# Gated cross attention on one core: another order of the opening, contiguous chunks, last batch in column halves

### What does this kernel compute?

```python
# x (32, 128, 512), memory (32, 128, 256), W_mem (512, 256), W_gate (512, 1024)
memory_proj = einsum('bme,de->bmd', memory, W_mem)
scores = einsum('bnd,bmd->bnm', x, memory_proj) / sqrt(512)
attn = softmax(scores)
memory_context = einsum('bnm,bmd->bnd', attn, memory_proj)
gate = sigmoid(einsum('bnf,df->bnd', concat([x, memory_context]), W_gate) + b_gate)
fused = x + gate * memory_context
out = fused * rsqrt(mean(fused ** 2, axis=-1) + 1e-6) * norm_w
```

### Which lines change?

The opening on TensorE becomes: first q (the first three chunks issue products as soon as their operand is there), gate of x of batch 0, the first chunk of the folded weights, scores, the other three chunks, transposes, then a with the gate of x of batch 1 around it. Loads and splits on SyncE, ScalarE and VectorE follow that order; GpSimd takes the first remainder of the transposed memory. The chunks of x, W_mem and W_gate are contiguous in memory, and x transposed lies chunk by chunk on chip. The warm-up has 8 matmuls in place of 12. The last batch goes through gate, context and the chain behind them in two halves of 256 columns, in banks of its own, and its second half is stored from ScalarE's queue.

```diff
-WARM_UP = 12
+WARM_UP = 8
...
-        xt_hi, xt_lo = sb("xt_hi", [P, 2, GB, DC, S], F32R), sb("xt_lo", [P, 2, GB, DC, S], F32R)
+        xt_hi, xt_lo = sb("xt_hi", [P, 2, DC, GB, S], F32R), sb("xt_lo", [P, 2, DC, GB, S], F32R)
...
-                sp.dma_start(xt_raw[:, p], x_t[g]).then_inc(ld_xt[p], 16)
+                sp.dma_start(xt_raw[:, p], x_t[g].rearrange("c p b s -> p c b s")).then_inc(ld_xt[p], 16)
...
-                sp.dma_start(w_raw[:, c, :], w_mem[:, c, :]).then_inc(ld_first[c], 16)
-                sp.dma_start(xt_raw[:, 0, :, c, :], x_t[0][:, :, c, :]).then_inc(ld_first[c], 16)
-            load_mt(0)
+                sp.dma_start(w_raw[:, c, :], w_mem[c]).then_inc(ld_w[c], 16)
+                sp.dma_start(xt_raw[:, 0, c], x_t[0][c]).then_inc(ld_x0[c], 16)
             for c in range(DC):
-                sp.dma_start(wc_raw[:, c, :], w_gate_t[:, DC + c, :]).then_inc(ld_wc[c], 16)
+                sp.dma_start(wx_raw[:, c, :], w_gate_t[c]).then_inc(ld_wx[c], 16)
+                if c == 1:
+                    load_mt(0)
+            for c in range(DC):
+                sp.dma_start(wc_raw[:, c, :], w_gate_t[DC + c]).then_inc(ld_wc[c], 16)
             load_m(0)
-            for c in range(DC):
-                sp.dma_start(wx_raw[:, c, :], w_gate_t[:, c, :]).then_inc(ld_wx[c], 16)
             sp.dma_start(wt_raw[:, :, :], w_mem_t).then_inc(ld_wt, 16)
             load_xt(1, 1)
-            sp.wait_ge(mt_lo_done, 1)
+            sp.wait_ge(mt0_lo_done, 1)
...
-            for h, cols in enumerate(HALVES):
-                sp.wait_ge(out_done, B + h)
-                sp.dma_start(out[NG - 1][:, GB - 1, cols], result[:, GB - 1, cols]).then_inc(stored[GB - 1], 16)
+            sp.wait_ge(out_done, B)
+            sp.dma_start(out[NG - 1][:, GB - 1, HALVES[0]], result[:, GB - 1, HALVES[0]]).then_inc(stored[GB - 1], 16)
...
+            pool.wait_ge(mt_hi_done, 1)
+            pool.tensor_tensor(mt[:, :, :, 1, :], mt_raw[:, :, :, :], mt[:, :, :, 0, :].bitcast(F32),
+                               ALU.subtract).then_inc(mt0_lo_done, 1)
...
+            pool.wait_ge(last_sq_done, 1)
+            pool.tensor_tensor(last_inv[:, :], last_sq[:, :], power[:, :], ALU.pow).then_inc(last_rms_done, 1)
...
+            def tanh_half(h, cols):
+                act.wait_ge(z_done, B + h)
+                act.activation(row[:, 1, cols], row[:, 1, cols], ACT.Tanh, scale=0.5).then_inc(tanh_done, 1)
+            def square_half(h, cols):
+                act.wait_ge(fused_done, B + h)
+                act.activation(squares[:, 1, cols], row[:, 1, cols], ACT.Square, scale=SCALE,
+                               accum_out=half_sq[:, h:h + 1]).then_inc(sq_done, 1)
...
-                act.wait_ge(ld_first[c], 32)
+                act.wait_ge(ld_w[c], 16)
                 hi(w_hi[:, c, :], w_raw[:, c, :]).then_inc(w_hi_done, 1)
-                hi(xt_hi[:, 0, :, c, :], xt_raw[:, 0, :, c, :]).then_inc(xt_hi_done, 1)
-            split_mt(0, reuse=False)
+                act.wait_ge(ld_x0[c], 16)
+                hi(xt_hi[:, 0, c], xt_raw[:, 0, c]).then_inc(xt_hi_done, 1)
+            for c in range(DC):
+                act.wait_ge(ld_wx[c], 16)
+                hi(wx_hi[:, c, :], wx_raw[:, c, :]).then_inc(wx_hi_done, 1)
+                if c == 1:
+                    split_mt(0, reuse=False)
             for c in range(DC):
                 act.wait_ge(ld_wc[c], 16)
                 hi(wc_hi[:, c, :], wc_raw[:, c, :]).then_inc(wc_hi_done, 1)
                 if c == 0:
                     split_q(0)
             split_m(0, reuse=False)
-            for c in range(DC):
-                act.wait_ge(ld_wx[c], 16)
-                hi(wx_hi[:, c, :], wx_raw[:, c, :]).then_inc(wx_hi_done, 1)
-                if c == 1:
-                    softmax(0)
+            softmax(0)
...
-            square(NG - 1, GB - 1)
+            for h, cols in enumerate(HALVES):
+                tanh_half(h, cols)
+            for h, cols in enumerate(HALVES):
+                square_half(h, cols)
+            act.wait_ge(out_done, B + 1)
+            act.dma_start(out[NG - 1][:, GB - 1, HALVES[1]], result[:, GB - 1, HALVES[1]]).then_inc(stored[GB - 1], 16)
...
+            def last_batch():
+                b = GB - 1
+                dve.wait_ge(out_done, B - 2)
+                for h, cols in enumerate(HALVES):
+                    dve.wait_ge(gate_made, B + h)
+                    dve.tensor_tensor(row[:, 1, cols], last_gate[h][:, cols], bias[:, cols], ALU.add).then_inc(z_done, 1)
+                    if h == 0:
+                        finish(NG - 1, GB - 2)
+                for h, cols in enumerate(HALVES):
+                    dve.wait_ge(tanh_done, B + h)
+                    dve.wait_ge(ctx_made, B + h)
+                    dve.scalar_tensor_tensor(out=row[:, 1, cols], in0=row[:, 1, cols], scalar=1.0,
+                                             in1=last_ctx[h][:, cols], op0=ALU.add, op1=ALU.mult).then_inc(u_done, 1)
+                    dve.wait_ge(u_done, B + h)
+                    dve.scalar_tensor_tensor(out=row[:, 1, cols], in0=row[:, 1, cols], scalar=0.5,
+                                             in1=x_rows[:, 1, b, cols], op0=ALU.mult, op1=ALU.add).then_inc(fused_done, 1)
+                dve.wait_ge(stored[b], 16 * (NG - 1))
+                for h, cols in enumerate(HALVES):
+                    dve.wait_ge(fused_done, B + h)
+                    dve.tensor_tensor(result[:, b, cols], row[:, 1, cols], gain[:, cols], ALU.mult).then_inc(scaled_done, 1)
+                    if h == 0:
+                        dve.wait_ge(sq_done, B)
+                        dve.tensor_scalar(half_eps[:, :], half_sq[:, 0:1], EPS, None, ALU.add).then_inc(half_eps_done, 1)
+                dve.wait_ge(sq_done, B + 1)
+                dve.wait_ge(half_eps_done, 1)
+                dve.tensor_tensor(last_sq[:, :], half_eps[:, :], half_sq[:, 1:2], ALU.add).then_inc(last_sq_done, 1)
+                dve.wait_ge(last_rms_done, 1)
+                dve.wait_ge(scaled_done, 2)
+                for cols in HALVES:
+                    dve.tensor_scalar(result[:, b, cols], result[:, b, cols], last_inv[:, :], None,
+                                      ALU.mult).then_inc(out_done, 1)
...
-                lo(xt_lo[:, 0, :, c, :], xt_raw[:, 0, :, c, :], xt_hi[:, 0, :, c, :]).then_inc(xt_lo_done, 1)
-            split_mt(0)
+                lo(xt_lo[:, 0, c], xt_raw[:, 0, c], xt_hi[:, 0, c]).then_inc(xt_lo_done, 1)
+            for c in range(DC):
+                dve.wait_ge(wx_hi_done, c + 1)
+                lo(wx_lo[:, c, :], wx_raw[:, c, :], wx_hi[:, c, :]).then_inc(wx_lo_done, 1)
             for c in range(DC):
                 dve.wait_ge(wc_hi_done, c + 1)
                 lo(wc_lo[:, c, :], wc_raw[:, c, :], wc_hi[:, c, :]).then_inc(wc_lo_done, 1)
                 if c == 0:
                     split_q(0)
             softmax_bias(0)
-            for c in range(DC):
-                dve.wait_ge(wx_hi_done, c + 1)
-                lo(wx_lo[:, c, :], wx_raw[:, c, :], wx_hi[:, c, :]).then_inc(wx_lo_done, 1)
-                if c == 1:
-                    normalise(0)
+            normalise(0)
...
+            def stage_first_q():
+                for c in range(DC - 1):
+                    pe.wait_ge(w_hi_done, c + 1)
+                    pe.wait_ge(xt_hi_done, c + 1)
+                    for k in range(EC):
+                        pe.matmul(ps_q[k][:, :], w_hi[:, c, chunk(k)], xt_hi[:, 0, c], start=c == 0, stop=False)
+                    pe.wait_ge(w_lo_done, c + 1)
+                    for k in range(EC):
+                        pe.matmul(ps_q[k][:, :], w_lo[:, c, chunk(k)], xt_hi[:, 0, c], start=False, stop=False)
+                    pe.wait_ge(xt_lo_done, c + 1)
+                    for k in range(EC):
+                        pe.matmul(ps_q[k][:, :], w_hi[:, c, chunk(k)], xt_lo[:, 0, c], start=False, stop=False)
+                c = DC - 1
+                pe.wait_ge(w_lo_done, c + 1)
+                pe.wait_ge(xt_lo_done, c + 1)
+                for k in range(EC):
+                    last = product(ps_q[k][:, :], (w_hi[:, c, chunk(k)], w_lo[:, c, chunk(k)]),
+                                   (xt_hi[:, 0, c], xt_lo[:, 0, c]), False, True)
+                    last.then_inc(q_made, 1)
+            def stage_wa(chunks):
+                for c in chunks:
+                    pe.wait_ge(wc_lo_done, c + 1)
+                    for k in range(EC):
+                        last = product(ps_ctx[k][:, :], (w_hi[:, c, chunk(k)], w_lo[:, c, chunk(k)]),
+                                       (wc_hi[:, c], wc_lo[:, c]), c == 0, c == DC - 1)
+                        if c == DC - 1:
+                            last.then_inc(wa_made, 1)
+            def stage_scores(g, first=False):
...
+            def last_batch(p):
+                b, n = GB - 1, B - 1
+                pe.wait_ge(z_done, n - 1)
+                pe.wait_ge(a_lo_done, n + 1)
```

(126 more changed lines are left out.)

### What did one profiled run look like?

The page is one execution under the profiler, slowest core; times in us unless marked ns, Lnnn a source line. Parts: engine busy times, 40 slices in busy tenths (PEclk is TensorE's granted clock), DMA queues, the critical chain, the costliest instruction groups (busy, mean ns, idle before and its releaser), DMA issues.

```text
span 276.3 us, 3781 instructions
## 1 busy us (share of the span) xinstructions
PE 265.9 (96%) x1284; PEld 221.0 (80%) x1284; DVE 204.8 (74%) x339; ACT 121.9 (44%) x280; POOL 37.9 (14%) x78
## 2 busy tenths in 40 slices
PE   8889999999999999999999999999999999999990
PEld 3577888888888888888888888888888888888880
DVE  2598959898498957989298965989298964868344
ACT  4567544634364442734355351734245431534221
POOL 1032801201111110101101100111102011111211
PEclk9979999999999999999999999999999999999999
DMA  5999760405613082313713083123503060112012
GB/s 163 308 412 413 300 229 4 151 2 205 253 38 114 38 337 83 106 47 136 324 38 114 0 324 132 51 101 97 206 17 135 2 228 0 42 38 76 24 52 76
DMA packets 13501, 37.39 MB, mean 135 GB/s; under 512 B 1328, under 2 KB 4144, under 8 KB 11568
## 3 DMA queue, kind: packets, MB, share of 16 engines
q1 hardware_dynamic: 13488, 37.23, 36.5%
HBM read 28.84 MB, written 8.39 MB: 135 GB/s over the span
## 4 chain that ended last, share of the span: by engine, by line
PE 92%; DMA 2%; SPq 2%; DVE 1%; ACT 1%; issue 0%; DVEq 0%; POOL 0%; ACTq 0%; POOLq 0%
PE ps_gate L560 16%; PE ps_gate L561 16%; PE ps_gate L562 16%; PE ps_ctx L560 6%; PE ps_ctx L562 6%; PE ps_ctx L561 6%; PE ps L566 6%; PE ps L567 6%; PE ps L561 5%; PE ps L560 5%; PE ps L562 5%; DMA mt_raw<-mem_t_dram 2%; PE ps L603 1%; SPq L188 1%; SPq L187 1%; DVE mt L382 0%
## 5 line engine op out<-in xcount | busy, mean ns | idle before, releaser
L560 PE MATMUL ps_gate<-wx_hi,xt_hi 128*128 128x512 f32 x128 | 50.7, 396 | 0.0
L561 PE MATMUL ps_gate<-wx_lo,xt_hi 128*128 128x512 f32 x128 | 50.0, 391 | 0.0
L562 PE MATMUL ps_gate<-wx_hi,xt_lo 128*128 128x512 f32 x128 | 49.9, 390 | 0.0
L442 DVE TENSOR_TENSOR row<-ps_gate,bias 128x512 f32<-128x512 f32 x32 | 22.1, 690 | 32.7 <-PE ps_gate L562 32.3
L307 ACT ACTIVATE row<-row 128x512 f32<-128x512 f32 x32 | 20.3, 633 | 55.3 <-DVE row L442 54.8
L245 POOL TENSOR_TENSOR safe_sq<-mean_sq,eps 128x1 f32<-128x1 f32 x32 | 9.2, 288 | 210.0 <-ACT squares L301 210.0
L562 PEld LDWEIGHTS ps_gate<-wx_hi,xt_lo 128*128 128x128 f32 x128 | 24.0, 188 | 5.2
L560 PEld LDWEIGHTS ps_gate<-wx_hi,xt_hi 128*128 128x128 f32 x128 | 24.1, 188 | 4.4
L561 PEld LDWEIGHTS ps_gate<-wx_lo,xt_hi 128*128 128x128 f32 x128 | 24.1, 188 | 4.2
L449 DVE SCALAR_TENSOR_TENSOR row<-row,ps_ctx 128x512 f32<-128x512 f32 x32 | 21.9, 686 | 5.4 <-ACT row L307 4.2
L560 PE MATMUL ps<-xt_hi,w_hi 128*128 128x512 f32 x64 | 25.2, 394 | 0.7 <-DVE xt_lo L382 0.7
(11 more groups left out here) (71 smaller groups left out, 524.2 us busy)
## 6 DMA issues: line engine op xcount, KB each, us to landing
x_rows<-x_dram SPq DMA_DIRECT2D x8, 1024.0 KB, 4.9
out_dram<-result SPq DMA_DIRECT2D x31, 256.0 KB, 2.1
xt_raw<-x_t_dram SPq DMA_DIRECT2D x7, 1024.0 KB, 7.2
mt_raw<-mem_t_dram SPq DMA_DIRECT2D x8, 512.0 KB, 6.7
m_raw<-mem_dram SPq DMA_DIRECT2D x8, 512.0 KB, 3.4
xt_raw<-x_t_dram SPq DMA_DIRECT2D x4, 256.0 KB, 3.8
result<-w_gate_t_dram SPq DMA_DIRECT2D x4, 256.0 KB, 6.7
wx_raw<-w_gate_t_dram SPq DMA_DIRECT2D x4, 256.0 KB, 7.5
```

Of the source, the lines that this page charges most:

```text
L442: dve.tensor_tensor(row[:, b % 2], ps_gate[b % 2][:, :], bias[:, :], ALU.add).then_inc(z_done, 1)
L560: pe.matmul(dst, left[0], right[0], start=first, stop=False)
L561: pe.matmul(dst, left[0], right[1], start=False, stop=False)
L562: return pe.matmul(dst, left[1], right[0], start=False, stop=end)
```

### How fast was the old version?

| what | value |
|---|---|
| time, median of 3 runs | 277.1 us (275.48 to 277.15) |
| the profiled execution: its own time, its span | 278.05 us, 276.3 us |
| busy in the span: PE, DVE, ACT, POOL | 265.9, 204.8, 121.9, 37.9 us |
| chain that ended last: PE, DMA, issuing queue of SyncE | 92%, 2%, 2% |
| DMA: moved, mean rate | 37.39 MB, 135 GB/s |

### Did it help?

The kernel needs nearly the same time, 0.46% more.

The changed kernel takes 277.85 us (median of 13 runs, 277.12 to 279.21) where the kernel before takes 276.33 us (13 runs, 275.42 to 277.68). The ratio is 1.0046, 95% interval 1.0028 to 1.0065: it is about 1.3 us slower. The profiled execution of the changed kernel took 279.21 us with a span of 277.4 us; both profiled executions lie above their medians, so stretches are compared here, and the size of the whole is taken from the ratio.

What follows compares the result with a forecast made beforehand. The prediction took TensorE to bound the kernel, so gains could come only in the opening and behind the last matmul. Its sum was 277.1 - 4.2 + 1.5 - 0.8 = 273.6 us, range 271.3 to 276.0.

Steps and rivals of the forecast that it cites:

- TensorE bounds the kernel outside the opening and the end: From about 20 us until the last batch TensorE is busy without a break, one 512-column matmul every 0.23 us.
- The last query chunk at 10.5 us: Opening: following the copies in the new order, the last query chunk was expected at about 10.5 us.
- Gate of x held to about 15 us by its remainders, scores done near 18.5, a gain of 4.2: Opening: scores done near 18.5 us against 20.04 before, with 2.7 us more work done, a gain of 4.2 us.
- the other side: Opening: low clock and GpSimd's subtraction leave no gain; end: halves cost 1 us; time 278 us, no separate chance given.
- 1.5 us given back behind the scores: Transposes and context: 1.4 us less filler before them while ScalarE still has softmax and copies, so 1.5 us lost.
- 0.8 us net from the halves: End: more matmul time, but a shorter serial chain and cheaper final products stored by two queues, 0.8 us net gain.

Runs made afterwards that it cites:

- the opening alone: The changed kernel with the end of before (last batch in one piece, both stores from SyncE): 278.26 us, ratio 1.0046 to the kernel before.

### Why was the prediction wrong?

The forecast was 273.6 us, a gain of 3.5; measured is a loss of about 1.3 us (277.85 against 276.33, ratio 1.0046).

The main cause: the change gave GpSimd one more float32 subtraction in the opening, and this one and the next each held VectorE's remainder of a weight chunk until GpSimd was through (2.43 and 2.86 us for an instruction of 0.69). In the new order TensorE, and the softmax in front of its next stage, hang on just these remainders. With both subtractions taken off GpSimd, in the same new order, the kernel took 275.27 us, ratio 0.9932 to before (0.9913 to 0.9951), by the ratios 3.1 us less than the changed kernel.

- *TensorE bounds the kernel outside the opening and the end.* Right: behind 36 us the two traces keep the same distance (1.78 us) to the last batch.
- *The last query chunk at 10.5 us.* Near: its last matmul begins at 11.03 us, 1.75 us before that of the kernel before (12.78). How much of it came from starting products before the remainders exist, and how much from the contiguous chunks, was not tried apart.
- *Gate of x held to about 15 us by its remainders, scores done near 18.5, a gain of 4.2.* This step failed. Gate of x ended at 19.4 us and the scores at 24.1, a loss of 1.35 us against the trace before. In another execution of this opening, with the end of before and earlier loads, they ended at 17.2 and 21.8, a gain of 0.9. Without the hold the step comes near: with both subtractions off GpSimd gate of x ended at 15.4 us and the scores at 19.5, a gain of 3.2. The price of the hold could be read before: three remainders took 4.08 us where single ones took 0.68, so one instruction bore about 2 us. The forecast named that row and the second subtraction, and still set no whole held instruction in front of a waiting matmul, and none in front of softmax.
- *The low clock and the GpSimd subtraction, named as the other side, with 278 us.* The low clock came (0.50 from 16 to 22 us), but as a follower. With dummy matmuls in the wait the clock stayed at 1.00, and only 0.7 us (0.27%) came back, because softmax on VectorE, counted from the start of the held remainder, was ready only 0.33 us sooner: TensorE waited 1.47 us for it. The other side's time was met by luck: of its two reasons the subtraction carried the cost, the opening lost about 1.3 us where it said nothing gained, and the 1 us that the halves were to cost did not come.
- *1.5 us given back behind the scores.* Too much: 0.43 us in the trace of the changed kernel (from 1.35 to 1.78 behind), and 0.89 with both subtractions off GpSimd (from 3.24 ahead to 2.35).
- *0.8 us net from the halves.* Near in the traces: 0.68 us from the last batch's first matmul to the end (11.39 against 12.07), with 0.3 us more of matmuls in it (5.91 against 5.60). In the times it is 0 in one pair of runs with and without the halves, and 1.35 us in another.

The Trainium skill, "SBUF — State Buffer", section "Who interferes with whom", says that a VectorE instruction with two inputs in SBUF (the on-chip memory of the tiles) contends with a GpSimd instruction that reads SBUF, and section "SBUF: two separate sides" that the second to start is blocked until the first is done. By that rule, the trace agrees: the held remainder began 0.47 us after GpSimd's subtraction (14.24 against 13.77), and took 2.43 us in place of 0.69; and where VectorE began 0.17 us first (23.47 against 23.64), GpSimd took 3.33 us in place of 2.40. It could have been read ahead for every remainder of a loaded tile, as both inputs lie in SBUF.

What stays open is what the new order alone is worth. Even with both subtractions off GpSimd the gain is 0.68%, about half of the 1.26% that the forecast stood for, and with the last batch in one piece again, as before, it is 0.19% (ratio 0.9981, 0.9953 to 1.0009), which is not clear of nothing. The forecast took its gain from one trace of the kernel before, of an execution 1.7 us above the median (278.05 against 276.33); that most executions had less to gain is likely, but not shown. With the old order and one of the subtractions moved to VectorE the kernel was slower than before (278.73 us, ratio 1.0107), since the moved instruction ran into another subtraction of GpSimd (3.42 us for 1.22).

### What carries over to other kernels?

A VectorE instruction that subtracts two SBUF tiles cost its own time here unless a GpSimd subtraction was already running; to move one such instruction to GpSimd can lengthen VectorE's chain by more than it takes off (here 1.22 us taken off, 1.74 added). Before giving GpSimd work, look at which VectorE instructions will start within its span and who waits for them, and which of the two starts first. And when TensorE's clock falls behind a wait, find what the wait hangs on first: keeping the clock up only carried TensorE to the next wait on the same chain.

### What did the hardware show that was not expected?

- The hold is nearly whole, not a slowdown: 2.43 us for a remainder that began 0.47 us into GpSimd's 2.35, 2.86 us under GpSimd's 2.81, and 3.42 us for an instruction of 1.22 that began 0.15 us into GpSimd's 2.49. The one that starts second is held: with the same two instructions the other way round, VectorE 0.17 us ahead, VectorE took 1.22 us and GpSimd 3.33. Remainders with one input in PSUM (where matmuls leave their sums) were not held: in the trace before, the two of the folded weights began at 27.37 and 28.0 us, the first while GpSimd subtracted from 25.73 to 28.23, and took 0.68 us each.
- The granted clock fell to 0.50 behind waits of TensorE of 1.94 us (before), 3.02 (after), 2.01 (the first subtraction moved to VectorE) and 2.45 (the opening alone), and stayed at 1.00 through waits of 1.01 us (both subtractions moved to VectorE), 1.64 and 1.84 (the order of before with one moved) and 2.08 (the first moved, in front of the transposes). So the length of the wait alone does not tell whether the clock falls.
